# A two-layer graph network on one core: three instead of two gathered tiles of a chunk copied column by column, with byte addresses made ahead and the relation factors in PSUM

**Profile.** How to read it: one execution, slowest core, us unless ns; L and a number is a source line. 1 busy time by engine, 2 the same in 40 slices (tenths; PEclk the granted TensorE clock), 3 DMA queues, 4 the chain that set the end, 5 groups by cost and what they waited for, 6 DMA issues and landing times.

```text
span 3850.4 us, 107412 instructions
## 1 busy us (share of the span) xinstructions
PE 2412.4 (63%) x16915; PEld 2001.1 (52%) x16916; DVE 2647.9 (69%) x12422; ACT 2374.8 (62%) x16665; POOL 2844.6 (74%) x2950
## 2 busy tenths in 40 slices
PE   3656666565657565666656666666666666676666
PEld 2444444443445443444455656656666556565566
DVE  7777777777777777777566666666666666666664
ACT  4555555555656555555366766667676767676675
POOL 7777777777777777777667777777777777777775
PEclk9666666666666666667677787787777888777778
DMA  3111111111111111111122222222222222222222
GB/s 94 31 31 32 31 31 30 32 30 32 30 32 30 32 31 31 30 31 31 27 69 59 62 63 63 59 62 62 58 66 58 65 59 64 59 61 61 61 59 47
DMA packets 194141, 182.59 MB, mean 47 GB/s; under 512 B 120681, under 2 KB 120782, under 8 KB 193358
## 3 DMA queue, kind: packets, MB, share of 16 engines
q0 software_dynamic: 93952, 96.39, 13.0%
q1 hardware_dynamic: 99326, 78.45, 7.8%
q10 hardware_dynamic: 144, 0.80, 0.1%
HBM read 164.19 MB, written 11.23 MB: 46 GB/s over the span
## 4 chain that ended last, share of the span: by engine, by line
POOL 38%; issue 26%; DVE 14%; DVEq 8%; ACT 7%; PE 4%; ACTq 2%; DMA 0%; POOLq 0%; SPq 0%
POOL gat L517 38%; DVE picked L1027 7%; DVEq L359 5%; ACT picked L654 4%; DVEq L1032 2%; DVE agg L1047 2%; DVE onehot L368 2%; ACTq L359 2%; PE bank L1209 1%; ACT agg L646 1%; PE bank L1221 1%; ACT L660 1%; PE bank L1223 1%; DVEq L1027 0%; ACTq L654 0%
## 5 line engine op out<-in xcount | busy, mean ns | idle before, releaser
L517 POOL DMA_INDIRECT gat<-p_tab,idx x1467 | 1384.1, 944 | 528.7 <-issue 418.3
L517 POOL DMA_INDIRECT gat<-x_rows,idx x1437 | 1417.5, 986 | 438.0 <-issue 438.0
L609 ACT ACTIVATE picked<-tabs 64x1 f32 x8448 | 894.0, 192 | 505.6 <-issue 504.7
L654 ACT ACTIVATE picked<-tabs 64x1 f32 x6912 | 771.4, 195 | 250.0 <-issue 240.6
L1027 DVE TENSOR_TENSOR picked<-tabs,zero 64x1 f32<-64x1 f32 x5376 | 708.0, 159 | 251.8 <-issue 251.4
L1181 PE MATMUL bank<-onehot,apart 128*128 128x128 f32 x3126 | 644.7, 370 | 0.0
L1181 PEld LDWEIGHTS bank<-onehot,apart 128*128 128x128 f32 x3126 | 550.5, 265 | 131.3 <-issue 131.3
L1101 PE MATMUL bank<-onehot,agg 128*65 128x128 f32 x3126 | 462.7, 311 | 172.2 <-ACT agg L660 172.2
L1116 PE MATMUL bank<-agg,w_st 128*64 128x256 f32 x784 | 277.4, 531 | 426.7 <-DVE agg L932 426.7
L906 DVE TENSOR_TENSOR picked<-tabs,zero 64x1 f32<-64x1 f32 x3840 | 449.8, 153 | 103.6 <-issue 98.5
L1101 PEld LDWEIGHTS bank<-onehot,agg 128*65 128x65 f32 x3126 | 415.2, 162 | 183.7 <-ACT agg L660 183.6
(11 more groups left out here) (142 smaller groups left out, 2608.6 us busy)
## 6 DMA issues: line engine op xcount, KB each, us to landing
agg<-edge_t SPq DMA_DIRECT2D x196, 256.0 KB
gat<-p_tab,idx POOLq DMA_INDIRECT x1467
gat<-x_rows,idx POOLq DMA_INDIRECT x1437
apart<-q_tab SPq DMA_DIRECT2D x196, 48.0 KB
q_tab<-q_st SPq DMA_DIRECT2D x49, 96.0 KB
p_tab<-p_st SPq DMA_DIRECT2D x49, 64.0 KB
tabs<-x_t SPq DMA_DIRECT2D x1, 3125.0 KB, 23.9
new_x<-apart SPq DMA_DIRECT2D x48, 64.0 KB
```

Source lines behind the costliest of these rows:

```text
L517: pool.indirect_dma_start(to, None, table, bass.IndirectOffsetOnAxis(ap=index, axis=0))\
L609: ins = act.activation(picked[0:D, t.place // U % 2, e:e + 1], tabs[0:D, bass.ds(node, 1)], ACT.Copy)
L654: ins = act.activation(picked[D:P, t.place // U % 2, e:e + 1], tabs[D:P, bass.ds(node, 1)], ACT.Copy)
```

**Old kernel.**

| | before |
|---|---|
| time, median of 3 | 3858.36 us |
| the profiled execution's own time | 3852.2 us, span 3850.4 us |
| GpSimd (POOL) busy | 2844.6 us, 74% |
| VectorE (DVE) busy | 2647.9 us, 69% |
| ScalarE (ACT) busy | 2374.8 us, 62% |
| TensorE (PE) busy | 2412.4 us, 63%, granted clock 0.728 |
| gathers, layer one / layer two | 1437 of 986 ns / 1467 of 944 ns |
| columns copied, layer one | ScalarE 8448 of 192 ns, VectorE 3840 of 153 ns |
| columns copied, layer two | ScalarE 6912 of 195 ns, VectorE 5376 of 159 ns |

**Reference program.**

```python
# layer one
h_src = feat[src]
for r in range(16):
    msg = msg + h_src * (etypes == r)[:, None] @ weight[r]
x = layernorm(x + segment_sum(msg, dst, num_segments=N))
# layer two
h = silu(concat([edge_attr, x[src], x[dst]]) @ W1_msg + b1_msg)
m = segment_mean(h @ W2_msg + b2_msg, dst)
hu = silu(concat([x, m]) @ W1_upd + b1_upd)
x = layernorm(x + hu @ W2_upd + b2_upd)
```

**Change tried.** The first layer copies three tiles of a chunk as columns in place of two (29 gathers a chunk for 30), 62 columns a group by ScalarE and 34 by VectorE. The list of nodes is turned once into byte addresses of the columns (4 x node + 16512 for layer one, with 2^24 more for the upper partitions in layer two), kept in a DRAM table, and the table of columns is seen as bytes, so that a loaded value is used as the address with a constant that cancels; this holds for both layers. The factors of each chunk are copied once into a PSUM bank as fp32, and the multiply of gathered rows reads them there; that of the copied tiles still reads them in SBUF. `hu` now lies in the space of `w_st`, set after layer one.

```diff
-BY_1, BY_2 = 2, 2
+BY_1, BY_2 = 3, 2
-ACT_1, DVE_1 = 44, 20
+ACT_1, DVE_1 = 62, 34
+COLUMNS_AT = 16512
+HALF_AT = 1 << 24
...
+        columns = sb("columns", [P, NP * 4], U8)
+        tabs = columns[:, :].bitcast(F32)
...
+        side_ps = bank[5][:, W:W + 2 * U * T * 2].rearrange("p (c n s) -> p c n s", c=2, s=2)
...
-        def node_values(eng, t, before, count, of):
+        def node_values(eng, t, before, count, of, first_at):
             start = BY_ENGINE * P - U * of + t.slot * of + before
             for first in range(start, start + count, LOADED):
                 n = min(LOADED, start + count - first)
-                _, nodes_ = nc.values_load_multi_w_load_instructions(
-                    rows_i[0:1, t.place // U, first:first + n], engines=[eng.engine], min_val=0,
-                    max_val=N - 1, skip_runtime_bounds_check_because="they are numbers of nodes")
-                yield from zip(range(first, first + n), nodes_)
+                _, at_ = nc.values_load_multi_w_load_instructions(
+                    rows_i[0:1, t.place // U, first:first + n], engines=[eng.engine], min_val=first_at,
+                    max_val=first_at + 4 * (N - 1), skip_runtime_bounds_check_because="they are places of nodes")
+                yield from ((e, at - first_at) for e, at in zip(range(first, first + n), at_))
+
+        def as_bytes(ap):
+            return ap.bitcast(U8)
...
+            sp.wait_ge(s_row, 18)
+            for k in range(2):
+                sp.dma_start(row_tab[k], row_at[k]).then_inc(s_rows, 16)
+            sp.wait_ge(s_rows, 32)
...
-                        for e, node in node_values(act, t, 0, ACT_1, ACT_1 + DVE_1):
-                            ins = act.activation(picked[0:D, t.place // U % 2, e:e + 1],
-                                                 tabs[0:D, bass.ds(node, 1)], ACT.Copy)
+                        for e, at_ in node_values(act, t, 0, ACT_1, ACT_1 + DVE_1, COLUMNS_AT):
+                            ins = act.activation(as_bytes(picked[0:D, t.place // U % 2, e:e + 1]),
+                                                 columns[0:D, bass.ds(at_, 4)], ACT.Copy)
...
+            dve.wait_ge(s_row, 16)
+            for to, first_at in zip(row_at, (COLUMNS_AT, HALF_AT + COLUMNS_AT)):
+                dve.tensor_scalar(to, row_i, 4.0, float(first_at), ALU.mult, ALU.add).then_inc(s_row, 1)
...
-            def by_side(t, first, n, rows):
+            def by_side(t, first, n, rows, picked_rows=False):
                 to = apart[:, t.slot % 2, first:first + n, :].rearrange("p t (s f) -> p t s f", s=2)
-                side = sides[:, bass.ds(t.n * T + first, n), :]
+                side = (sides[:, bass.ds(t.n * T + first, n), :] if picked_rows else
+                        side_ps[:, t.place // U % 2, t.slot * T + first:t.slot * T + first + n, :])
...
+                        if t.slot == 0:
+                            dve.tensor_copy(side_ps[:, t.place // U % 2, :, :],
+                                            sides[:, bass.ds(t.n * T, U * T), :]).then_inc(r_side, 1)
...
-                        for e, node in node_values(dve, t, ACT_1, DVE_1, ACT_1 + DVE_1):
-                            ins = dve.tensor_tensor(picked[0:D, t.place // U % 2, e:e + 1],
-                                                    tabs[0:D, bass.ds(node, 1)], zero[0:D, :], ALU.add)
+                        for e, at_ in node_values(dve, t, ACT_1, DVE_1, ACT_1 + DVE_1, COLUMNS_AT):
+                            ins = dve.tensor_tensor(as_bytes(picked[0:D, t.place // U % 2, e:e + 1]),
+                                                    columns[0:D, bass.ds(at_, 4)], as_bytes(zero[0:D, :]),
+                                                    ALU.add)
```

More of the change, by code:

```diff
@@ L9 @@
 I32 = mybir.dt.int32
+U8 = mybir.dt.uint8
 ALU = mybir.AluOpType
@@ L91, in gnn_kernel @@
     assert (ACT_1 + DVE_1) * U == BY_1 * P and (ACT_2 + DVE_2) * U == BY_2 * P
+    row_tab = nc.dram_tensor("row_tab", (2, *src_rows.shape), I32).ap()
     p_tab = nc.dram_tensor("p_tab", (NP, D), F32).ap()
@@ L104, in sems @@
             return [sem(f"{name}{i}") for i in range(n)]
-        lists = sb("lists", [P, max(NT, U * BY_ENGINE * P + 256)], I32)
+        columns = sb("columns", [P, NP * 4], U8)
+        tabs = columns[:, :].bitcast(F32)
+        lists = sb("lists", [P, max(NT, U * BY_ENGINE * P, NG * (H + 2) + 256)], I32)
         fits_i = sb("fits_i", [1, 1], I32)
         fits_f = sb("fits_f", [1, 1])
-        tabs = sb("tabs", [P, NP])
         x1u = sb("x1u", [P, NB, 2 * D])
@@ L139, in gnn_kernel @@
         rinv = sb("rinv", [P, 2])
-        hu = sb("hu", [P, 2, P])
         ident = sb("ident", [P, P])
@@ L164, in gnn_kernel @@
         ring = agg_1[0:D1, 7216:7216 + RING + W]
+        hu = w_st[:, 0:2 * P // D, :].rearrange("p (b k) f -> p b (k f)", b=2)
         toff_i = lists[0:1, 0:NT]
@@ L171, in gnn_kernel @@
         rows_i = lists[D:D1, 0:U * BY_ENGINE * P].rearrange("p (u e) -> p u e", u=U)
-        zero_bf = lists[D:D1, U * BY_ENGINE * P:U * BY_ENGINE * P + 256].bitcast(BF16)
+        zero_bf = lists[32:33, NG * (H + 2):NG * (H + 2) + 256].bitcast(BF16)
         x1u_1 = x1u[:, :, :].rearrange("p b f -> p (b f)")
@@ L196, in gnn_kernel @@
         rel_i = onehot_1[:, 0:NT].bitcast(I32)
+        ROWS = src_rows.shape[0]
+        row_i = onehot_1[0:ROWS, NT:NT + BY_ENGINE * P].bitcast(I32)
+        row_at = [picked[0:ROWS, k, :].bitcast(I32) for k in range(2)]
         qwin = apart_1[:, 0:384].bitcast(BF16).rearrange("p (u f) -> p u f", u=U)
@@ L226, in gnn_kernel @@
         s_base = sem("s_base")
+        s_row = sem("s_row")
+        s_hu = sem("s_hu")
+        s_rows = sem("s_rows")
         s_wps = sem("s_wps")
@@ L245, in gnn_kernel @@
         r_two = sem("r_two")
+        r_side = sem("r_side")
         m_mid = sem("m_mid")
@@ L388, in _ @@
             sp.dma_start(src_i[:, 0:U * T], src_tab[:, 0:U * T]).then_inc(s_src0, 16)
+            sp.dma_start(row_i, src_rows).then_inc(s_row, 16)
             sp.dma_start(tb_i, dst_tab[0:1, :].to_broadcast([P, NT])).then_inc(s_tb, 16)
@@ L404, in _, with load_rows @@
                 sp.dma_start(to, of).then_inc(s_w, 16)
-            def load_rows(n, slot, sem_):
-                sp.dma_start(rows_i[0:1, slot, :], src_rows[bass.ds(n, 1), :]).then_inc(sem_[slot], 16)
+            def load_rows(layer, n, slot, sem_):
+                sp.dma_start(rows_i[0:1, slot, :], row_tab[layer, bass.ds(n, 1), :]).then_inc(sem_[slot], 16)
             def store_pq(t):
@@ L420, in _ @@
                 for n in range(1, U + 1):
-                    load_rows(n, n % U, r_rows)
+                    load_rows(0, n, n % U, r_rows)
                 def chunk_step(at):
@@ L428, in chunk_step @@
                             sp.sem_inc(sp_turns, 1)
-                            load_rows(t.n + U, t.slot, r_rows)
+                            load_rows(0, t.n + U, t.slot, r_rows)
                         store_pq(t)
@@ L463, in _ @@
                 for n in range(2):
-                    load_rows(n, n, e_rows)
+                    load_rows(1, n, n, e_rows)
                 def edge_step(at):
@@ L476, in edge_step @@
                             sp.sem_inc(sp_turns, 1)
-                            load_rows(t.round + 2, (t.place // U + 2) % U, e_rows)
+                            load_rows(1, t.round + 2, (t.place // U + 2) % U, e_rows)
                     if t := chunk_of(at(STORE)):
@@ L638, in _ @@
                 pipeline(act, NC, 0, between, 1, peeled=2)
+            act.wait_ge(s_hu, 1)
             with act.If(fits > 0):
@@ L652, in edge_step @@
                             act.sem_inc(act_turns, 1)
-                        for e, node in node_values(act, t, 0, ACT_2, ACT_2 + DVE_2):
-                            ins = act.activation(picked[D:P, t.place // U % 2, e:e + 1],
-                                                 tabs[D:P, bass.ds(node, 1)], ACT.Copy)
+                        for e, at_ in node_values(act, t, 0, ACT_2, ACT_2 + DVE_2, HALF_AT + COLUMNS_AT):
+                            ins = act.activation(as_bytes(picked[D:P, t.place // U % 2, e:e + 1]),
+                                                 columns[D:P, bass.ds(at_, 4)], ACT.Copy)
                         if t.slot == U - 1:
@@ L697, in _ @@
             dve.memset(w_ea[:, :], 0)
-            dve.memset(hu[:, :, :], 0)
             dve.memset(w_fin[:, D:D1], 0)
@@ L701, in _ @@
             dve.wait_ge(s_mean, 1)
-            dve.memset(hu[:, :, D:D1], 1.0)
             dve.memset(w_fin[D:D1, D:D1], 1.0).then_inc(s_zero, 1)
+            dve.wait_ge(s_row, 16)
+            for to, first_at in zip(row_at, (COLUMNS_AT, HALF_AT + COLUMNS_AT)):
+                dve.tensor_scalar(to, row_i, 4.0, float(first_at), ALU.mult, ALU.add).then_inc(s_row, 1)
             dve.wait_ge(s_tb, 16)
@@ L912, in rel_step @@
                         wait_from(dve, r_seg, t, 2, H)
+                        if t.slot == 0:
```

(13 more changed lines are left out.)

**Predicted.** GpSimd's gathers were taken to bound both layers before, VectorE layer one after the change. 3858 less 50 us in layer one and 60 in layer two gave about 3748 us; predicted 3750, range 3640 to 3870.

**Effect.** Slower: a run takes 23.2% more time than it did.

| | before | after |
|---|---|---|
| time, median | 3858.74 us (4 runs, 3853.91 to 3859.48) | 4753.94 us (4 runs, 4753.77 to 4756.33) |
| ratio | | 1.2325, 95% interval 1.2303 to 1.2346 |
| span of the profiled execution | 3850.4 us | 4754.5 us |
| instructions | 107412 | 89474 |
| GpSimd in layer one, busy + idle | 1417.5 + 438.0 us | 1311.0 + 1463.6 us |

The account below looks back on a forecast made before the run.

Parts of the forecast that it names:

- the longer register loads, the copy and one more batch add some 3 us: Layer one, VectorE: longer address loads, the copy of factors and one more batch add some 3 us a chunk.
- the strongest way to the other side: Layer one: columns stay at 109 ns, VectorE needs some 43 us a chunk, kernel about 4050 us; chance of slower 0.18.
- GpSimd's floor in layer one is 36.2 us a chunk: Layer one: 29 gathers at 1.248 us could cost GpSimd 36.2 us a chunk, up to 122 us less over 47 chunks.
- a multiply with both operands in SBUF stretches gathers: Layer one: gathers meeting it took 1.38 us, not about 0.94; factors in PSUM should remove the mean's excess, 988 against 943 ns.
- cheaper columns: VectorE's column copies: byte addresses remove the register arithmetic between them, taking a column from 109 to an estimated 65 ns.
- VectorE's load with three tiles: Layer one: 136 columns cost about what 80 did, plus some 3 us; VectorE bounds near 37.5 to 38 us, 50 us less.
- layer two: Second layer: cheaper columns remove most of GpSimd's wait for VectorE's indices, about 85 us in 1900; 60 us less.

**Why the prediction was wrong.**

**The main cause.** VectorE's list of addresses started at entry 62 of a group. Its two loads of 16 register values then began 8 bytes off a multiple of 16 bytes, and each lasted 3.6 to 4.1 us, where loads of 16 that begin on such a multiple lasted 1.1 to 1.5 us. VectorE mostly stood still for 2.1 to 3.0 us before the copies that needed the values, against about 0.4 us for an aligned load between two runs of copies. Over 192 groups VectorE's idle time before its column copies grew from 104 to 1034 us, and the whole kernel by 895 us. With the same work loaded as 2, 16, 16 in place of 16, 16, 2, so that the loads of 16 begin at a multiple of 16 bytes, the kernel took 3882.9 us in place of 4753.9; and the kernel before the change, with its 20 numbers loaded as 2, 16, 2 in place of 16, 4, took 4418.2 us (one run) in place of 3856.4: the load that had moved lasted 3.6 us for 1.3, and 2.88 us of nothing followed it. No other part of the change is needed for it.

The Trainium skill, Runtime: NRT & Kernel Launch, section Instruction fetch mechanics, states that a register load from HBM takes about 200 ns for each register, even in bulk. The loads here are from SBUF, and the trace agrees with that figure only for those that begin off a multiple of 16 bytes: the load of 16 lasts 3.61 us and the load of 2 behind it 0.53 us, (3.61 - 0.53) / 14 = 0.22 us for each value. Begun on the multiple, and also behind another load, loads of 4, 12 and 16 values last 0.35, 0.86 and 1.11 us, 0.25 us for every four. That the one goes value by value and the other four at a time is a reading of these durations; offsets of 4 and 12 bytes were not run.

**Wrong: the step "the longer register loads, the copy and one more batch add some 3 us" a chunk.** This was the price of the longer loads, of the copy of the factors and of one more batch of added results. The loads were priced by their size alone, and nothing asked where in the list they begin. VectorE's idle time before its column copies grew by 930 us over 192 groups, 19.4 us for the four groups of a chunk, and the chunk went from 38.8 to 58.4 us. No row of the kernel before shows such a load, since all of its loads began at multiples of four entries; what could be seen is that 44 and 36 are such multiples and 62 is not, so that the new split left what had been measured.

**Wrong: the strongest way to the other side.** This rival had the columns staying at 109 ns and a time of 4050 us. The columns did get cheaper; the loss came from between them, and the time lay outside both that and the range.

**Right: GpSimd's floor in layer one is 36.2 us a chunk.** The gathers alone were forecast to need 29 x 1.248 us. With 68 columns for ScalarE and 28 for VectorE, and nothing else of the change altered, the kernel took 3721.7 us, with 29 gathers in 36.2 us.

**Right: a multiply with both operands in SBUF stretches gathers.** Layer one's mean gather fell from 986 to 943 ns with the factors in PSUM, and with aligned loads and the factors in SBUF it was 989 ns against 944 over the same stretch. In the kernel before, all 116 of layer one's 1437 gathers that lasted over 1 us, up to 2.0, begin while such a multiply runs; gathers that begin ahead of it take 0.94 us. The Trainium skill, SBUF — State Buffer, section Who interferes with whom, says that a VectorE instruction with two SBUF inputs contends with a GpSimd instruction that reads SBUF; the trace agrees in so far as the gather slows and recovers with the place of one operand (989 and 944 ns). VectorE's column copies in layer one also have both operands in SBUF, and no gather beside them was stretched before the change. In the whole time the place of the factors was worth only 15 us at the split of 62 and 34, since GpSimd waited for VectorE there.

**Right in kind, missed in size: cheaper columns.** The arithmetic between copies did go: the instructions of the run fell from 107,412 to 89,474 although there are 6144 more copies. VectorE's column came to 80 ns, not 65, and ScalarE's to 102 ns, hardly less than the 104 before. ScalarE gained otherwise: the idle time of 0.7 to 0.95 us before many of its runs of 16 is gone, so its loads now run behind its copies.

**Mis-sized: VectorE's load with three tiles.** The forecast was that VectorE would bound layer one "near 37.5 to 38 us a chunk". With aligned loads at 34 columns a group it was 40.1 us, so that even without the fault the split of 62 and 34 takes 0.7% more time than before, not 50 us less. The prediction's own terms do not give its figure: VectorE's turn of 38.8 us less some 2 us of true waiting, plus 3 us of new work, makes 39.8 us, close to what was measured. VectorE had less to spare than the forecast used, and its 136 columns a chunk at 80 ns in place of 65 took 2 us more. Two tiles with the new addresses and factors, 37.4 us a chunk and bounded by GpSimd, took 3770.2 us: with aligned loads and 34 columns a group on VectorE the third tile costs 113 us over that, with 28 columns it gains 48 us.

**Half right: layer two.** Most of the wait for indices was forecast to go, about 85 us in 1900, and 60 us to be won. The wait did go, but GpSimd's busy and idle time there fell only from 1912.8 to 1904.1 us, 9 us. GpSimd's waits before (first row) and after (for what, then us in total, times, longest us):

```profile
POOL gat L517 <- DVE idx L811: 110.3, 95, 30.9
POOL gat L540 <- DVE idx L838: 1104.2, 221, 18.6
POOL gat L540 <- DMA p_tab<-p_st: 47.1, 1, 47.1
```

All 110.3 us of before are in layer two, 30.9 us of them one wait at its start. After the change 1095.1 of the 1104.2 us are in layer one, so that 9 us are left of 79 inside layer two, 70 us less. Three terms that the forecast had at nothing took most of this back: the one wait at the layer's start became 47.1 us, 16 more; idle "issue" grew by 19 us; and the mean gather grew from 944 to 961 ns, 26 us over 1467. The longer gathers are few and lie in one place (shortest/median/longest in ns):

```profile
L517 POOL DMA_INDIRECT gat<-p_tab,idx x1467: 938/944/961, 1941.1 to 3822.0; - x184
L540 POOL DMA_INDIRECT gat<-p_tab,idx x1467: 940/944/1607, 2874.1 to 4730.2; - x184
```

The median stayed at 944 ns; 109 gathers last over 1 us, up to 1.61, and each of them overlaps VectorE's column copies, which before stretched none. The same kind of copies stretches none in layer one, so what makes them do it in layer two stays open; no run isolates it. VectorE now waits 443.7 us for gathers in layer two, so GpSimd sets its pace.

**What to carry to other kernels.**

When a list is cut into pieces that are loaded into registers, choose the cut so that every long load begins at a multiple of 16 bytes from the start of the list; a split between engines is a choice of alignment as well as of balance. Where an engine has an unexplained "issue" gap, look at the register instructions in it, which busy times leave out, and compare their durations in other places of the trace (here 1.1 to 1.3 us against 3.6); then ask what differs in their operands' addresses. And price a shift of work for the engine with little time left by the gaps as well as by the operations.

**What the runs showed of the hardware that had not been expected.**

- A load of 16 register values from SBUF by VectorE that begins 8 bytes past a multiple of 16 lasts 3.6 to 4.1 us (entries 46, 62, 78) and left gaps of 1.9 to 3.6 us. Begun at a multiple of 16 bytes, 32-byte boundary or not (entries 36 and 44, 64 and 80), it lasts 1.1 to 1.5 us and left most often 0.4 us or none. A load of 2 lasts 0.53 us behind other loads and 0.76 us as a group's first, whether it begins at entry 44 or at 62. Loads begun 4 or 12 bytes off, and unaligned loads of many values on other engines, were not run.
- Copies of four bytes by an address straight from a register: 16 take 1.28 us on VectorE, 80 ns each, and 61 take 6.24 us on ScalarE, 102 ns each. With register arithmetic between them it was 109 and 104 ns.
- A gather by GpSimd takes 0.94 us, and up to 2.0 us (in the kernel before) where it begins while VectorE multiplies two SBUF operands of 1024 columns; with one operand of that multiply in PSUM the mean of layer one is 943 to 944 ns. In layer two single gathers beside VectorE's back-to-back copies of four bytes took up to 1.6 us.
